# Criss-cross attention with whitening: every loop written out as straight code

## What was changed

Each hardware loop (`Fori`) becomes a Python loop, so that its body is written out once for each turn. n and j are then plain numbers, and the values awaited and the addresses are constants. The same matmuls, vector operations and transfers are left, in the same order on each engine. The core of the diff:

```diff
-    ds = bass.ds
...
-            with sp.Fori(0, N) as n:
+            for n in range(0, N):
...
                 for a, b in ((1, 2), (2, NQ // QS)):
-                    with sp.Fori(a, b) as j:
+                    for j in range(a, b):
                         for u in range(QS):
                             sp.wait_ge(x_seen, n * NQ + j * QS + (u + 1 - QS))
                             sp.wait_ge(qk_ready, n * NQ + j * QS + (u + 1 - QS))
-                            sp.dma_start(xq[:, u, :, :], x_px[n, :, :, ds((j * QS + u) * TQ, TQ)]).then_inc(xq_loaded[u], 16)
+                            sp.dma_start(xq[:, u, :, :], x_px[n, :, :, (j * QS + u) * TQ:(j * QS + u + 1) * TQ]).then_inc(xq_loaded[u], 16)
...
-            with sp.Fori(1, N - 1) as n:
+            for n in range(1, N - 1):
...
-            with pool.Fori(0, N) as n:
+            for n in range(0, N):
...
-            with act.Fori(0, N) as n:
+            for n in range(0, N):
...
                 for a, b in ((0, NQ // 2 - 3), (NQ // 2 - 3, NQ // 2)):
-                    with act.Fori(a, b) as j:
+                    for j in range(a, b):
                         for u in range(2):
                             t = j * 2 + u
                             act.wait_ge(qk_ready, n * NQ + t + 1)
-                            nc.scalar.activation(qk_raw[:, ds(t * TQ, TQ)], bank[:, u, 0:TQ], ACT.Identity,
+                            nc.scalar.activation(qk_raw[:, t * TQ:(t + 1) * TQ], bank[:, u, 0:TQ], ACT.Identity,
                                                  bias=bias_qk).then_inc(qk_free, 1)
...
-            with act.Fori(0, N - 1) as n:
+            for n in range(0, N - 1):
...
-            with dve.Fori(0, N) as n:
+            for n in range(0, N):
...
-                with dve.Fori(0, NQ // QS) as j:
+                for j in range(0, NQ // QS):
                     for u in range(QS):
                         dve.wait_ge(xq_loaded[u], n * (NQ // QS * 16) + j * 16 + 16)
-                        nc.vector.tensor_reduce(xmax[:, ds(j * QS + u, 1)], xq[:, u, :, :], AX.XY, ALU.max,
+                        nc.vector.tensor_reduce(xmax[:, j * QS + u:j * QS + u + 1], xq[:, u, :, :], AX.XY, ALU.max,
                                                 apply_absolute_value=True).then_inc(x_seen, 1)
...
-            with dve.Fori(0, N - 1) as n:
+            for n in range(0, N - 1):
...
-            with pe.Fori(0, N) as n:
+            for n in range(0, N):
...
-                with pe.Fori(0, NQ // QS - 1) as j:
+                for j in range(0, NQ // QS - 1):
                     for u in range(QS):
                         project_qk(j * QS + u, u, j + 1)
...
-            with pe.Fori(0, N - 1) as n:
+            for n in range(0, N - 1):
```

## The computation

```python
q = einsum('nchw,oc->nohw', x, wq) + bq      # 64 channels; k likewise
v = einsum('nchw,oc->nohw', x, wv) + bv      # 512 channels
e_row = einsum('ncyx,ncyi->niyx', q, k)
e_col = where(diag, -1e30, einsum('ncyx,ncix->niyx', q, k))
attn = softmax(concatenate([e_row, e_col], axis=1), axis=1)
out = einsum('niyx,ncyi->ncyx', a_row, v) + einsum('niyx,ncix->ncyx', a_col, v)
y = gamma * out + x
# whitening: T is y minus its mean, by groups of 16 channels, all samples and pixels
f_cov = 0.999 * (T @ T^T / N) + 0.001 * eye
result = inv(cholesky(f_cov)) @ T
```

## Baseline

| what | value |
|---|---|
| time before, median of 3 | 5514.65 us (5491.71 to 5529.03) |
| the profiled execution's own time | 5504.69 us |
| its span | 5503.0 us |
| instructions in the profile | 112469 |
| PE busy | 4764.1 us (87%), 41538 matmuls |
| PEld busy | 3757.9 us (68%) |
| DVE busy | 3160.7 us (57%) |
| ACT busy | 2212.7 us (40%) |
| POOL busy | 1369.1 us (25%) |
| HBM read and written | 898.21 MB and 453.55 MB, 246 GB/s over the span |
| DMA queues of instructions | 337 packets with 5.52 MB, and 194 with 1.59 MB |

### Profiler output for the unedited kernel

How to read it: one execution, slowest core, us unless ns; L and a number is a source line. 1 busy time by engine, 2 the same in 40 slices (tenths; PEclk the granted TensorE clock), 3 DMA queues, 4 the chain that set the end, 5 groups by cost and what they waited for, 6 DMA issues and landing times.

```text
span 5503.0 us, 112469 instructions
## 1 busy us (share of the span) xinstructions
PE 4764.1 (87%) x41538; PEld 3757.9 (68%) x41538; DVE 3160.7 (57%) x3927; ACT 2212.7 (40%) x2895; POOL 1369.1 (25%) x1067
## 2 busy tenths in 40 slices
PE   8987999889988998799988998899979998687776
PEld 5777677776778677767777677867776777543333
DVE  6645674567556765567456755675556745633333
ACT  3543355235533454335523552345433552233332
POOL 1640056003710263005500471026300550000000
PEclk9998999899988999799989998899989998899999
DMA  6579757995699668975799569966897579699999
GB/s 221 183 211 288 261 163 219 276 281 178 216 243 278 213 199 221 273 259 155 226 280 287 162 217 240 280 211 198 221 276 257 155 225 285 210 399 428 428 428 401
DMA packets 862435, 1396.77 MB, mean 254 GB/s; under 512 B 42544, under 2 KB 731216, under 8 KB 830160
## 3 DMA queue, kind: packets, MB, share of 16 engines
q1 hardware_dynamic: 647536, 898.83, 57.2%
q10 hardware_dynamic: 214368, 490.83, 24.0%
HBM read 898.21 MB, written 453.55 MB: 246 GB/s over the span
## 4 chain that ended last, share of the span: by engine, by line
issue 61%; POOL 20%; DMA 12%; PE 6%; DVE 1%; SPq 1%; POOLq 0%; ACT 0%; ACTq 0%; DVEq 0%
POOL xs L415 11%; DMA att<-y_dram 9%; POOL pbuf L429 5%; POOL att L421 3%; PE bank L1042 2%; PE pair L1042 1%; DMA xs<-v_dram 1%; PE pair L994 1%; PE pair L920 1%; DMA vbuf<-v_dram 0%; PE misc L1014 0%; POOLq L414 0%; PE bank L1004 0%; SPq L347 0%; PE bank L943 0%
## 5 line engine op out<-in xcount | busy, mean ns | idle before, releaser
L415 POOL TENSOR_TENSOR xs<-xt,xs 128x512 fp32r<-128x512 f32 x576 | 891.4, 1549 | 3118.9 <-ACT xs L476 3118.0
L920 PE MATMUL pair<-wv_hi,xs 128*128 128x512 f32 x4608 | 1569.0, 406 | 98.1 <-POOL xs L415 90.4
L812 DVE SCALAR_TENSOR_TENSOR qk<-pair,cst,qk 128x768 f32<-128x768 f32 x768 | 781.4, 1017 | 740.9 <-PE pair L994 740.2
L920 PEld LDWEIGHTS pair<-wv_hi,xs 128*128 128x128 f32 x4608 | 877.8, 190 | 320.5 <-POOL xs L415 121.7
L920 PE MATMUL pair<-wv_lo,xs 128*128 128x512 f32 x2304 | 911.3, 396 | 0.0
L680 DVE SCALAR_TENSOR_TENSOR vbuf<-pair,cst,vbuf 128x512 f16<-128x512 f32 x576 | 405.3, 745 | 576.9 <-ACT vbuf L483 576.9
L476 ACT CAST xs<-xt 128x512 fp32r<-128x512 f32 x576 | 377.4, 657 | 765.0 <-PE pair L920 579.4
L610 ACT ACTIVATE ytr<-bank,cst 128x512 f16<-128x512 f32 x384 | 262.8, 687 | 1017.2 <-PE bank L1004 527.8
L951 PE MATMUL bank<-att,wqk 128*128 128x384 f32 x1536 | 515.0, 498 | 43.3 <-issue 43.3
L881 DVE TENSOR_SCALAR att<-pair,cst 128x384 f32<-128x384 f32 x384 | 237.1, 618 | 460.2 <-PE pair L1042 458.2
L994 PE MATMUL pair<-att,vbuf 96*128 96x96 f16 x6144 | 350.2, 221 | 171.3 <-DMA vbuf<-v_dram 170.1
(11 more groups left out here) (138 smaller groups left out, 6447.6 us busy)
## 6 DMA issues: line engine op xcount, KB each, us to landing
att<-x SPq DMA_DIRECT2D x192, 768.0 KB, 5.7
xt<-x SPq DMA_DIRECT2D x288, 512.0 KB, 4.2
v_dram<-vbuf ACTq DMA_DIRECT2D x288, 512.0 KB, 5.3
qk<-x SPq DMA_DIRECT2D x192, 768.0 KB, 9.8
y_dram<-qk ACTq DMA_DIRECT2D x192, 768.0 KB, 8.2
out<-att ACTq DMA_DIRECT2D x128, 1152.0 KB, 18.6
att<-y_dram SPq DMA_DIRECT2D x120, 1152.0 KB, 17.9
xt<-v_dram SPq DMA_DIRECT2D x256, 384.0 KB, 8.9
```

Of the source, the lines that this page charges most:

```text
L415: pool.tensor_tensor(xs[:, q, 1, :, :], xt[:, t % 2, :, q::SUB], xs[:, q, 0, :, :].bitcast(F32), ALU.subtract).then_inc(xs_lo, 1)
L812: nc.vector.scalar_tensor_tensor(dst, part, v_down, dst, ALU.mult, ALU.add).then_inc(pair_free, 1)
L920: last = nc.tensor.matmul(pair[:, t % 2, q, :], lhs, rhs, start=i == 0, stop=i == len(terms) - 1)
```

## Forecast, written ahead of the run

The prediction took the kernel, where the change acts, to be bound by a jump between samples. From 5514.65 us it took 40 for the pauses and 8 for register work and handshakes: 5466 us, range 5420 to 5515.

## On the chip

The kernel now needs 1.4% less time.

| | median us | lowest to highest |
|---|---|---|
| before | 5519.58 | 5491.71 to 5529.03 |
| everything written out | 5439.24 | 5433.45 to 5447.07 |

The ratio is 0.9864, with a 95% interval of 0.9825 to 0.9902: about 75 us less, between 54 and 97; the two medians are 80 us apart. The profiled execution took 5447.07 us (span 5445.3), which is 57.6 us less than the profiled one of before. So a comparison of the two traces shows less than the medians do: before, the profiled execution was 15 us under the median, after it was 8 us over it. The profile holds 97912 instructions instead of 112469, while the counts of matmuls and of vector, scalar and GpSimd operations are the same.

The account below looks back on a forecast made before the run.

Parts of the forecast that it names:

- the main cause: Boundary between samples: TensorE and VectorE pause at a jump, 7 times, 43.3 us in all; 7 x 5.7 = 40 us saved.
- the projection of q and k is matmul-bound: Projection of q and k: bound by matmuls, TensorE busy 47.20 us of 49.
- The small term, 8 us for register work ahead of waits: VectorE's chain of small steps, whose waits lose register work, and other handshakes: 1 us a sample, 8 us saved.
- the strongest way to gain more: Handshakes: register work delays many of them, at 2 to 3 us a sample beyond the 1 us estimated.
- Aggregation and the last stage were called bound by transfers: Aggregation: DMA at 1.05 of full share, 170.1 us TensorE idle for one v buffer; last stage: DMA share 0.95.
- the last stage's loop costs nothing: Last stage: its loop's jumps hide behind transfers, with DMA at 398 GB/s.
- The other side: Straight code must be fetched and stalls TensorE: 24 projection groups a sample, 0.3 us each, 58 us, so 5525 us.

## Afterwards

### Why the prediction was right, and what it missed

The prediction was faster by about 50 us, to 5466 us; measured were 5439.24 us against 5519.58, 80 us less by the medians (ratio 0.9864, interval 0.9825 to 0.9902, so between 54 and 97 us). The time lies in the predicted range, and the main cause was named rightly. The gain was undersized all the same, and the outcome that it held for likelier did not come: a time within 1% had a chance of 0.54, and one faster by over 1%, which was measured, 0.37. Of the 32 us by which the saving fell short, 4 are in the pauses, 17 in slow matmuls behind them, for which there was no term, and 11 in a part that is open.

**The main cause.** Each engine's loop over the samples ends in a jump back over the code of a whole sample. TensorE then stands still for about 6.2 us, and VectorE for 5.5. TensorE's branch instruction is recorded with 5.99 to 6.16 us each time that it is taken. Both engines are on the path there. With the samples written out, the gap between TensorE's last matmul of a sample and the first of the next went from between 6.09 and 6.26 us to -0.14, seven times: 44.3 us. The prediction had left 0.5 us of each and said 40. Three kernels show that it is the far jump. With only the loops over samples written out, and all others kept, the time was 5434.59 us, the whole gain. With only those others written out it was 5515.01 us beside 5518.09, no gain. With two samples in a turn, so that three jumps were left of seven, it was 5480.31 us, and the pause of 6.05 to 6.08 us stood at those three boundaries and not at the other four.

**What kind of jump.** When each sample stood in a loop of one turn, with a branch taken to the code right behind it, the time was 5443.89 us and the gap 0.04 to 0.08 us. The jumps back of the short loops cost next to nothing either (508.5 us for the eight projections with them, 507.6 without). So neither a taken branch nor a backward one costs 6 us as such; one that leads a whole sample's code away does. This fits a rule of the Trainium skill, "Runtime: NRT & Kernel Launch", section "Instruction fetch mechanics": an engine reads ahead in sequence only, and a taken branch to code outside what it holds waits until a DMA has fetched it. The traces agree: each of the ten pauses behind a far jump (seven in the kernel before, three with two samples a turn) holds a packet of 16 KB of an instruction queue 2.9 to 3.1 us behind the last matmul and two of 8 KB at 1.3 to 1.7 and 3.7 to 3.8 us, and idle pauses of 5.7 us put into straight code hold none in five cases of seven and never that pattern. One packet took 0.3 or about 1 us; what fills the rest of the 6 us isn't shown. By another page of the Trainium skill, "Advanced Engine Details and Errata", section "Control Flow Timing", a branch and a compare-and-branch are about 51 and 108 ns. Here the trace has the compare-and-branch of a loop of one turn, which isn't taken, at 0.07 to 0.08 us on TensorE, and the whole boundary took about 0.2 us more than in straight code, which is of that size.

**The step that failed: "the projection of q and k is matmul-bound", so nothing more is to be had there.** It was true that TensorE was busy for 47.20 us of 49, and the conclusion was wrong, since busy matmuls can be slow ones; the row of the profile that shows this had the granted clock at 0.92. In the 6.2 us behind the first pause the clock was 0.50 (1.2 GHz), with 11 matmul records where the straight code has 23 at 1.00 (2.4 GHz); behind the other six its mean over that time was 0.66 to 0.71. The projections took 65.5 to 66.8 us behind a jump and 63.5 in the straight code: 16.8 us over all. The prediction had no term for it. That TensorE's idle time brings it was shown by putting a pause of 5.68 us into the straight code: idle, it made the projections 16.0 us longer (523.6 us, with the clock at 0.50 for a while behind each pause) and the kernel took 5494.78 us; filled with matmuls whose result nobody reads, they took 507.3 us at a clock of 1.00, and the kernel 5472.85 us.

**The small term, 8 us for register work ahead of waits.** It isn't confirmed, and it may be too small. The pauses and the slow matmuls make 61.1 of the 80 us. What is left, about 20 us, shows in three comparisons of medians. With two samples a turn the kernel took 46 us more than with the loops over samples written out alone (5434.59), where three jumps account for 3 x 61.1 / 7 = 26. The kernel before took 24.6 us more than the straight code with its idle pauses, 21 when the pauses' lengths are evened out. And writing out the loops over samples alone gave 83.5 us (5518.09 - 5434.59). This part went with the loops of several turns and not with the number of pauses. The traces place it in aggregation: 2033 to 2041 us in the three kernels that work out the sample's part of each wait in registers (before, short loops written out alone, two samples a turn), 2012 to 2025 in the five others, 19 us between the means and no overlap. The stage of v and energies goes the other way, 2179 to 2184 against 2186 to 2195 us, so that 10 us are left of both together. The prediction had named, as the strongest way to gain more, register work that costs 2 to 3 us a sample beyond its 1; 20 us are 2.5 a sample in all. Register work is a candidate. The code that the loops fetch again is another: the second instruction queue moved twice as much in these three kernels (1.59 to 1.71 MB against 0.77 to 0.82). No run separates the two, and this part stays open.

**What held.** Aggregation and the last stage were called bound by transfers. The last stage took 699.3 us before and 699.1 after, and in aggregation TensorE waited 170.1 and 178.1 us for one buffer of v. That the last stage's loop costs nothing came true, but for another reason than the one given, that its jumps hide behind transfers: TensorE's branch there, back over 96 matmuls, took 0.08 to 0.23 us, so there was nothing to hide.

**The other side.** Straight code was to be slower if its fetches stalled TensorE where a short loop had run from what was already there, for 5525 us. That didn't happen: the matmuls show no wait for "issue" in the projection after, and the two instruction queues moved less, 5.44 and 0.82 MB instead of 5.52 and 1.59.

### What to carry to other kernels

A loop whose body is long can pay at each turn for its jump back, here about 6 us on TensorE and VectorE at once: look in the timeline for a moment at which the engines on the path idle for "issue" together, and multiply it by the turns. Where the code must stay small, two bodies in a turn bring a part of it, here 38 us where writing out all samples brought 84; loops with a short body (24 or 96 matmuls here) can stay. And when such a pause goes, count what it did to TensorE's clock behind it, here 16.8 us beside the pauses' 44.3: a stage that is fully busy at a clock of 0.50 isn't at its floor.

### What the runs showed of the hardware

- The jump's cost is very even: a gap of 6.09 to 6.26 us on TensorE at seven boundaries and of 5.45 to 5.56 us on VectorE, with two samples a turn 6.05 to 6.08 on TensorE, and with the short loops written out 5.73 to 5.81.
- Not every engine pays it. In the kernel before, from its branch to its next instruction, ScalarE needed 5.0 to 5.3 us and SyncE 5.4 to 5.9, but GpSimd, with about 270 instructions a turn, only 0.23 to 0.26. With two samples a turn, so about 535 instructions, GpSimd's jump took 2.5 to 2.9 us, while TensorE's, over twice the code too, stayed at 6.
- In an idle pause of 5.68 us, with no jump in it, TensorE's clock fell to 0.50, and its mean over the 6.2 us behind the pause was 0.50 at one boundary and 0.60 to 0.71 at the other six.
- The second instruction queue moved 1.59 to 1.71 MB in the three kernels with a loop of several turns over the samples, whether they jump seven times or three, and 0.77 to 0.82 MB in the others. It doesn't follow the number of jumps, and no run explains what the difference is.
- In kernels that wait on values held in registers, the trace names "issue" where it names a DMA after: TensorE's weight loads in aggregation waited 323.1 us for "issue" before, over all three buffers of v; after, they waited 366 us for the same three, put down to their loads. For the first buffer alone that is 169.8 us for "issue" before and 195.7 us for its loads after. The chain that ended last was 61% "issue" before and 2% after. So that part of "issue" was no time that the straight code saved, only a wait without a name.
